# Two expert stages: each f32 product as three products of rounded parts, in one unrolled block

## The chip, the core and the metric

The kernel runs on one core of a Trainium2 chip. The metric is the device time of one execution, in microseconds (us). The core has five engines with a queue each: TensorE (PE, matrix products; PEld is its weight load), VectorE (DVE), ScalarE (ACT), GpSimd (POOL) and SyncE (SP, which issues the loads here). They wait for each other only through semaphores. Products land in eight PSUM banks; the other operands lie in SBUF. TensorE's clock is granted at two levels, 1.2 and 2.4 GHz; the profile gives the mean as a share of the higher one.

## The reference, cut to what matters

The model has four gated cross-attention blocks with a feed-forward stage each. Two of the feed-forward stages are mixtures of experts over all 16 x 56 = 896 tokens of width 256. In the second block (f1b here) there are 32 experts with 8 chosen per token, in the fourth (f3b) 8 experts with 2 chosen, and each stage has one shared expert more. All experts are computed for all tokens; an expert that wasn't chosen has the weight 0.

```python
# f1b: wfull is 0 where the expert was not chosen
g = jnp.einsum('th,ehi->tei', t, Wg)
u = jnp.einsum('th,ehi->tei', t, Wu)
act = jax.nn.silu(g) * u
moe = jnp.einsum('tei,te,eih->th', act, wfull, Wd)
shared = jax.nn.silu(t @ Wsg) * (t @ Wsu) @ Wsd
return resid + (moe + shared)
# f3b: the token is scaled before the expert
rin = xf[tok_idx] * sc_sorted[:, None]
h = jax.nn.silu(rin @ w1[e].T) * (rin @ w3[e].T)
out_sorted = out_sorted + m * (h @ w2[e].T)
```

## The kernel before, in words

The program is a row of stages (x0, f0, x1, f1, x2, f2, x3, f3), and inside a stage a row of blocks. A block gives each engine a list of instructions written out by hand. At its end all engines meet at a barrier, and a `reset` clears the stage's semaphores behind another. Only f1b and f3b are touched, both by the function `experts`: f1b is called from `transformer_moe`, f3b from `token_moe`.

A job is one expert and one half of the tokens (448 columns). The tokens stand transposed in `tokT` (width on partitions, in two halves k). `up(n)` makes the gate product a and the up product b: for each of the two banks two f32 products, one per k (line 2829). ScalarE takes Silu of a (line 2876); VectorE scales b by the expert's weight for each token (2860). In f3b VectorE scales a too (2855), before Silu (2871). GpSimd multiplies the two into `act` (2887). `down(n)` multiplies `act` into the two output halves (2837), which stay in four PSUM banks over all experts. TensorE's order is up(n), down(n-1).

The shared expert has a block of its own. Then come rounds of 8 experts in f1b (4 in f3b): all but the last round in a loop with a register (`Fori`), where SP loads the next round's experts into the same buffers as soon as `down` is through with them. The last block adds the residual to the sums (f1b alone, 2920), copies them out (2938), transposes them back (2928) and adds them, gated, to the running x (2945). Before the first block, one block loads the shared expert and the first round and waits for the shared one; SP issues all of these loads in it.

The banks of a and b rotate through four (`bank_of`): job n takes banks 2n and 2n+1, modulo 4, and may overwrite one when the engine that read it two jobs earlier has signalled `copied`.

## Time and profile before

| | us |
|---|---|
| median of 3 runs | 4922.49 (4909.76 to 4930.6) |
| profiled execution | 4918.62 |
| its span | 4916.8 |
| busy TensorE / VectorE / ScalarE / GpSimd | 4145.4 / 2627.2 / 2014.4 / 1614.0 |
| mean granted clock | 0.911 |
| stage f1b, first load to the next stage | 345.6 |
| stage f3b, first load to the store of the result | 107.2 |

The profile is one execution. Busy times of the engines overlap, so they don't add up to the span, and a matmul's duration includes time in which the next one already runs: the distance from start to start is what a product costs in a row of products. A plain f32 product appears as two matmul records with a weight load each, a product of rounded parts (`F32R`, written fp32r by the profile where an engine makes it) as one. Shapes are partitions x columns. Behind a row's count, `[x <-engine ...]` is how long the engine had stood and what ended the wait; PEq is TensorE's own queue of waits and branches. In the rows of a time line the first two numbers are start and duration in us.

### The profile page before, as it was taken

What the parts mean: (1) busy time and instruction counts of PE and PEld (TensorE: products, weight loads), DVE (VectorE), ACT (ScalarE), POOL (GpSimd) and SP (SyncE); (2) the same over time, 40 slices, a digit from 0 to 9 for tenths busy, and PEclk for the clock granted to TensorE, in tenths of its full rate; (3) what the DMA queues carried; (4) which work ended last, traced back from release to release, by engine and by line L of the source; (5) the groups of instructions that cost most, each with busy time, mean ns of one, the idle gap of its engine ahead of it and who ended that gap; (6) DMA issues with size and microseconds to landing.
All of it is one profiled execution on the core that took longest, in us unless ns stands there. A gap on an engine that the chain in (4) does not pass through costs nothing. (4 is left out here: it accounts for less than half of the span.)

```text
span 4916.8 us, 79350 instructions
## 1 busy us (share of the span) xinstructions
PE 4145.4 (84%) x30154; PEld 3401.5 (69%) x30154; DVE 2627.2 (53%) x5937; ACT 2014.4 (41%) x3336; POOL 1614.0 (33%) x1130
## 2 busy tenths in 40 slices
PE   6999449996868799699999965669999999999967
PEld 5777338885756544377777753359999999999963
DVE  5777554446757411266666662545555555555542
ACT  5777323332212211156555542234444444444421
POOL 3333013332212122111111101446556556556521
PEclk9999659997988899889998988779999999999988
DMA  3333025530000122111111111321001101001002
GB/s 117 99 102 101 26 70 171 162 88 1 1 1 1 58 78 90 38 49 46 47 37 50 43 52 37 85 69 30 30 27 30 31 26 31 30 26 30 27 1 68
DMA packets 168182, 259.20 MB, mean 53 GB/s; under 512 B 75916, under 2 KB 141644, under 8 KB 159036
## 3 DMA queue, kind: packets, MB, share of 16 engines
q1 hardware_dynamic: 167820, 254.25, 17.3%
q8 instruction: 242, 3.96, 0.3%
q14 instruction: 120, 0.98, 0.1%
HBM read 236.25 MB, written 17.98 MB: 52 GB/s over the span
## 5 line engine op out<-in xcount | busy, mean ns | idle before, releaser
L694 DVE CUSTOM_DVE_ANT_0 xh_soft<-xh_s,xh_mask 128x500 f32<-128x500 f32 x768 | 491.1, 675 | 150.6 <-PE xh_s L606 145.8
L616 PEld LDWEIGHTS xh_t<-tables,xh_soft 128*125 128x125 f32 x3072 | 383.0, 197 | 67.2 <-issue 46.1
L858 ACT ACTIVATE xh_probsT<-xh_t 125x512 f32<-125x512 f32 x640 | 339.6, 598 | 219.1 <-PE xh_t L616 218.9
L616 PE MATMUL xh_t<-tables,xh_soft 128*125 128x128 f32 x3072 | 417.8, 291 | 4.9 <-ACT xh_probsT L858 4.2
L851 ACT ACTIVATE xh_soft<-xh_soft,xh_neg_max 128x1500 f32<-128x1500 f32 x256 | 392.6, 1545 | 17.4 <-DVE xh_neg_max L702 17.4
L1312 DVE CUSTOM_DVE_ANT_0 xg_soft<-xg_s,xgw_mask 128x500 f32<-128x500 f32 x384 | 246.6, 677 | 283.3 <-PE xg_s L1222 282.4
L878 POOL TENSOR_TENSOR xh_ctx_low<-xh_ctxT,xh_ctx_high 128x1000 fp32r<-128x1000 f32 x96 | 223.5, 2346 | 519.8 <-ACT xh_ctx_high L838 516.2
L1411 POOL TENSOR_TENSOR xg_soft<-xg_soft,xg_recip 128x1500 f32<-128x1500 f32 x128 | 344.0, 2687 | 10.0
L1366 ACT ACTIVATE xg_soft<-xg_soft,xg_neg_max 128x1500 f32<-128x1500 f32 x128 | 198.1, 1548 | 332.8 <-DVE xg_neg_max L1316 332.8
L1246 PE MATMUL xg_o<-xg_probsT,xg_values 125*128 125x224 f32 x1536 | 303.0, 354 | 6.2 <-ACT xg_probsT L1373 5.3
L1246 PEld LDWEIGHTS xg_o<-xg_probsT,xg_values 125*128 125x128 f32 x1536 | 287.2, 191 | 7.2 <-ACT xg_probsT L1373 5.6
L1187 PE MATMUL xg_s<-xgw_wk_high,xgw_ctx_high 128*125 128x256 f32 x768 | 227.3, 296 | 43.3 <-POOL xgw_ctx_low L1393 25.6
L1296 DVE SCALAR_TENSOR_TENSOR xg_keys_low<-xg_s,column_vectors,xg_keys_high 128x500 fp32r<-128x500 f32 x192 | 133.1, 734 | 225.1 <-ACT xg_keys_high L1352 224.8
L2829 PE MATMUL f1b_s<-f_tokT,f1b_wgu 128*128 128x448 f32 x528 | 214.8, 552 | 28.8 <-PEq L95 28.8
L1199 PE MATMUL xg_s<-xgw_wv_high,xgw_ctx_high 128*125 128x256 f32 x768 | 221.4, 288 | 1.9 <-DVE xg_keys_low L1296 0.4
L1986 POOL TENSOR_SCALAR x_k_exp<-x_k_exp 125x512 f32<-125x512 f32 x96 | 142.8, 1489 | 241.9 <-ACT x_k_exp L1956 241.8
L1187 PE MATMUL xg_s<-xgw_wk_low,xgw_ctx_high 128*125 128x256 f32 x768 | 219.0, 285 | 0.0
L1187 PE MATMUL xg_s<-xgw_wk_high,xgw_ctx_low 128*125 128x256 f32 x768 | 218.9, 285 | 0.0
L1199 PE MATMUL xg_s<-xgw_wv_high,xgw_ctx_low 128*125 128x256 f32 x768 | 216.0, 281 | 0.0
L1199 PE MATMUL xg_s<-xgw_wv_low,xgw_ctx_high 128*125 128x256 f32 x768 | 215.5, 281 | 0.0
L637 PE MATMUL xh_o<-xh_probsT,xh_values 125*32 125x112 f32 x6144 | 197.4, 273 | 6.1 <-ACT xh_probsT L858 4.5
L637 PEld LDWEIGHTS xh_o<-xh_probsT,xh_values 125*32 125x32 f32 x6144 | 151.2, 114 | 70.2 <-issue 68.1
(483 smaller groups left out, 10625.0 us busy)
## 6 DMA issues: line engine op xcount, KB each, us to landing
xh_ctxT<-ctxT SPq DMA_DIRECT2D x32, 1500.0 KB, 7.4
xh_values<-ctx SPq DMA_DIRECT2D x16, 1500.0 KB
x_ctxT<-ctxT SPq DMA_DIRECT2D x16, 1500.0 KB, 22.2
x_ctx_rows<-ctx SPq DMA_DIRECT2D x16, 1500.0 KB
xgw_raw<-ctxT SPq DMA_DIRECT2D x48, 500.0 KB, 4.0
f1b_weight<-f_weights SPq DMA_DIRECT2D x32, 448.0 KB, 4.5
xh_mask<-mask_BxSxS_ff SPq DMA_DIRECT2D x32, 328.1 KB
f1b_wgu<-f_wgu SPq DMA_DIRECT2D x33, 256.0 KB, 2.8
```

What stands on the lines that cost most here:

```text
L616: mm = pe.transpose(bank[0:KC, i * 128:(i + 1) * 128], soft[m % 8][:, n * KC:(n + 1) * KC], ident)
L637: mm = pe.matmul(out, values[b % 2][:, n, 32 * (4 * half + k):32 * (4 * half + k) + 32], moving, start=(n == 0), stop=(n == NKC - 1))
L694: v.tensor_tensor_reduce(soft[m % 8][:, j * THIRD:(j + 1) * THIRD], bank[:, 0:THIRD], add, 1.0, -3.0e38, ALU.add, ALU.max, tops[g % 2][:, ...
L851: a.activation(soft[m % 8][:, :], soft[m % 8][:, :], ACT.Exp, bias=neg_max[:, m % RING:m % RING + 1], accum_out=sums[:, m % RING:m % RING ...
L858: a.activation(probsT[m % 4][:, 4 * q:4 * q + 4, :], bank[0:KC, :].rearrange("p (i n) -> p i n", i=4), ACT.Copy).then_inc(copied, 1)
L878: g.tensor_tensor(ctx_low[b % copies][:, :, cols], ctxT[:, :, cols], whole(ctx_high[b % copies][:, :, cols]), ALU.subtract).then_inc(s["lo ...
L1187: mm = pe.matmul(bank[0:KC, d * 256:(d + 1) * 256], lhsT, rhs, start=(k == 0), stop=(k == len(pairs) - 1))
L1199: mm = pe.matmul(bank[0:KC, d * 256:(d + 1) * 256], lhsT, rhs, start=(k == 0), stop=(k == len(pairs) - 1))
L1246: mm = pe.matmul(out, values[:, k, group * 128:(group + 1) * 128], moving, start=(k == 0), stop=(k == NKC - 1))
L1312: v.tensor_tensor_reduce(soft[m % 3][:, cols], bank[:, 0:THIRD], mask[:, cols], 1.0, -3.0e38, ALU.add, ALU.max, tops[m % 2][:, j:j + 1]).t ...
L1411: g.tensor_tensor(soft[m % 3][:, :], soft[m % 3][:, :], recip[:, r:r + 1].to_broadcast([128, SK]), ALU.mult).then_inc(s["p_ready"], 1)
L2829: mm = pe.matmul(bank[:, 0:HALF], wgu[i][:, k, m * 128:(m + 1) * 128], columns(k, h), start=(k == 0), stop=(k == 1))
```

## The change

Every number that goes into a product is split into two parts: high is the number rounded to the F32R format, low is what is left, rounded again. A product is then high x high + high x low + low x high (`split_parts`, which other stages already use). ScalarE makes the high part with a copy; VectorE makes the low part with a subtraction. The tokens are split once per stage, each expert's weights once, `act` once per job. The weights' parts have three buffers, those of `act` two.

All blocks of a stage become one, with every expert written out; the shared expert comes first. A ring of six buffers takes the experts' loads: SP asks for a slot again when the weights' low parts have been made and the scaled b of the expert's second half is out. TensorE's order is up(n), down(n-2). The banks keep their rotation. The memset of `yT` moves from the loading block into VectorE's list ahead of its first job, the copy out and the transposes follow in the same lists, and the stage has one reset at its end in place of two.

```diff
+    RING, LAG = 6, 2
...
+        order = [count] + list(range(count))
+        jobs = [(x, h) for x in range(count + 1) for h in range(2)]
...
+                for x, e in enumerate(order):
+                    i = x % RING
+                    arrives = s[f"weights_in{i}"]
+                    if x >= RING:
+                        sy.wait_ge(s["wgu_low"], x - RING + 1)
+                        sy.wait_ge(s["wd_low"], x - RING + 1)
+                        sb.copied(sy, ("b", 2 * (x - RING) + 1))
+                    sy.dma_start(wgu[i][:, :, :], wgu_dram[e].rearrange("(k p) n -> p k n", p=128)).then_inc(arrives, 16)
+                    sy.dma_start(wd[i][:, :], wd_dram[e]).then_inc(arrives, 16)
+                    if x:
+                        sy.dma_start(weight[i][:, :], weights_dram[e:e + 1, :].to_broadcast([128, TOKENS])).then_inc(arrives, 16)
...
+                def up(n):
+                    x, h = jobs[n]
+                    pe.wait_ge(s["wgu_low"], x + 1)
...
+                        pairs = [pair for k in range(2) for pair in split_parts(
+                            wgu_high[x % 3][:, k, cols], wgu_low[x % 3][:, k, cols], tok_high[:, k, half], tok_low[:, k, half])]
...
+                def down(n):
+                    x, h = jobs[n]
+                    pe.wait_ge(s["wd_low"], x + 1)
+                    pe.wait_ge(s["act_low"], n + 1)
...
+                pe.wait_ge(s["tok_low"], 2)
+                for n in range(len(jobs) + LAG):
+                    if n < len(jobs):
+                        up(n)
+                    if n >= LAG:
+                        down(n - LAG)
...
+            @block.vector
...
+                wgu_parts(0)
+                for k in range(2):
+                    v.wait_ge(s["tok_high"], k + 1)
+                    v.tensor_tensor(tok_low[:, k, :], token_columns(k), whole(tok_high[:, k, :]), ALU.subtract).then_inc(s["tok_low"], 1)
+                wd_parts(0)
+                v.memset(yT[:, :, :, :, :], 0.0).then_inc(s["padded"], 1)
+                for n, (x, h) in enumerate(jobs):
...
+                    if x < count:
+                        (wd_parts if h else wgu_parts)(x + 1)
+                    if n:
+                        act_parts(n - 1)
+                    if n >= 2:
+                        v.wait_ge(s["act_ready"], n - 1)
+                    if scale_gate and x:
+                        bank, done = sb.get(v, ("a", n))
+                        v.tensor_tensor(a_part[n % 2][:, :], bank[:, 0:HALF], weight[x % RING][:, part], ALU.mult).then_inc(done, 1)
+                    bank, done = sb.get(v, ("b", n))
...
+            @block.scalar
             def _(a):
+                def wgu_parts(x):
+                    arrived(a, x)
+                    if x >= 3:
+                        a.wait_ge(s["down_done"], 2 * (x - 3) + 2)
+                    a.activation(wgu_high[x % 3][:, :, :], wgu[x % RING][:, :, :], ACT.Copy).then_inc(s["wgu_high"], 1)
...
+                def act_parts(n):
+                    a.wait_ge(s["act_ready"], n + 1)
+                    if n >= 2:
+                        a.wait_ge(s["down_done"], n - 1)
+                    a.activation(act_high[n % 2][:, :], act[n % 2][:, :], ACT.Copy).then_inc(s["act_high"], 1)
...
+                for n, (x, h) in enumerate(jobs):
+                    if x < count:
+                        (wd_parts if h else wgu_parts)(x + 1)
+                    if n:
+                        act_parts(n - 1)
...
+            @block.gpsimd
+            def _(g):
+                for n, (x, h) in enumerate(jobs):
+                    g.wait_ge(s["silu_done"], n + 1)
+                    sb.copied(g, ("b", n))
+                    if n >= 2:
+                        g.wait_ge(s["act_low"], n - 1)
```

TensorE in the middle of an f1b round, before: two products into each of the banks s0 and s1 for `up`, then two for `down` of the job before (the first digit of f1b_sum is the output half, the second the half of the tokens; the digit of wgu and wd is the buffer).

```order
L2829 MATMUL f1b_s0<-f1_tokT,f1b_wgu2 128x448 x2
L2829 MATMUL f1b_s1<-f1_tokT,f1b_wgu2 128x448 x2
L2837 MATMUL f1b_sum01<-f1b_act1,f1b_wd1 128x448
L2837 MATMUL f1b_sum11<-f1b_act1,f1b_wd1 128x448
L2829 MATMUL f1b_s2<-f1_tokT,f1b_wgu2 128x448 x2
```

The same place after the change: six products for bank s1, the last rows of an `up`, and the first of a `down`.

```order
L2808 MATMUL f1b_s1<-f1b_tok_high,f1b_wgu_high2 128x448
L2808 MATMUL f1b_s1<-f1b_tok_low,f1b_wgu_high2 128x448
L2808 MATMUL f1b_s1<-f1b_tok_high,f1b_wgu_low2 128x448
L2819 MATMUL f1b_sum00<-f1b_act_high0,f1b_wd_high1 128x448
L2819 MATMUL f1b_sum00<-f1b_act_low0,f1b_wd_high1 128x448
L2819 MATMUL f1b_sum00<-f1b_act_high0,f1b_wd_low1 128x448
```

The three rows of s1 stand there twice, once for each k. A job had 4 + 2 f32 products and has 12 + 6 of rounded parts; `down` now belongs to the job two back and uses the expert before (buffers 1, not 2).

VectorE in f1b had one instruction a job, the scaled b:

```order
L2860 TENSOR_TENSOR f1b_b_part0<-f1b_s1,f1b_weight3 128x448
L2860 TENSOR_TENSOR f1b_b_part1<-f1b_s3,f1b_weight3 128x448
L2860 TENSOR_TENSOR f1b_b_part0<-f1b_s1,f1b_weight4 128x448
L2860 TENSOR_TENSOR f1b_b_part1<-f1b_s3,f1b_weight4 128x448
L2860 TENSOR_TENSOR f1b_b_part0<-f1b_s1,f1b_weight5 128x448
```

It now has three: a low part of the next expert's weights, the low part of the job before, and the scaled b.

```order
L2850 TENSOR_TENSOR f1b_wgu_low2<-f1b_wgu5,f1b_wgu_high2 128x512
L2859 TENSOR_TENSOR f1b_act_low1<-f1b_act1,f1b_act_high1 128x448
L2882 TENSOR_TENSOR f1b_b_part0<-f1b_s1,f1b_weight4 128x448
L2855 TENSOR_TENSOR f1b_wd_low2<-f1b_wd5,f1b_wd_high2 128x256
L2859 TENSOR_TENSOR f1b_act_low0<-f1b_act0,f1b_act_high0 128x448
L2882 TENSOR_TENSOR f1b_b_part1<-f1b_s3,f1b_weight4 128x448
```

So b of a job stands in VectorE's queue behind the low part of the job before it, which it didn't before. ScalarE's queue has the same pattern: a high part of the weights, the high part of the job before, then Silu.

## Rows read from the trace of the kernel before

**Rows 1.** Stretch; busy PE, PEld, DVE, ACT, POOL; granted clock; DMA share, GB/s

```profile
1698.89:2044.53 345.64, 312.67 (x840) 157.40 (x840) 46.18 (x75) 38.98 (x71) 74.46 (x66) 0.96 0.26 80
...
1804.85:1808.00 3.15, 3.15 (x5) 1.51 (x6) 0.00 (x0) 0.32 (x1) 0.00 (x0) 0.60 0.38 138
...
4804.77:4911.98 107.21, 89.96 (x232) 44.18 (x232) 26.21 (x43) 13.44 (x23) 20.32 (x18) 0.91 0.21 68
```

**Rows 2.** Groups by line, stage f1b: shapes, count | busy, mean ns | idle before

```profile
L2887 POOL TENSOR_TENSOR f1b_act<-f1b_a_part,f1b_b_part 128x448 f32<-128x448 f32 x66 | 74.5, 1128 | 266.7 <-DVE f1b_b_part L2860 233.8 <-DVE f1b_b_part L2862 32.9
...
L2860 DVE TENSOR_TENSOR f1b_b_part<-f1b_s,f1b_weight 128x448 f32<-128x448 f32 x64 | 39.9, 624 | 266.1 <-PE f1b_s L2829 266.1
L2876 ACT ACTIVATE f1b_a_part<-f1b_s 128x448 f32<-128x448 f32 x66 | 35.8, 543 | 276.9 <-PE f1b_s L2829 276.9
```

**Rows 3.** Time line of TensorE, both stages: start, duration, work, wait before

```profile
1714.91 8.84 PE L2829 MATMUL f1b_s<-f_tokT,f1b_wgu 128*128 128x448 f32 x16 [18.85 <-PEq L95]
...
1892.09 3.17 PE L2829 MATMUL f1b_s<-f_tokT,f1b_wgu 128*128 128x448 f32 x8
...
1950.72 3.17 PE L2829 MATMUL f1b_s<-f_tokT,f1b_wgu 128*128 128x448 f32 x8
...
1960.38 5.14 PE L2829 MATMUL f1b_s<-f_tokT,f1b_wgu 128*128 128x448 f32 x13 [2.75 <-PEq L95]
...
2031.77 1.77 PE L2837 MATMUL f1b_sum<-f1b_act,f1b_wd 128*128 128x448 f32 x4 [0.47 <-POOL f1b_act L2887]
2034.28 3.80 PE L2920 MATMUL f1b_sum<-tables,f_residual 128*128 128x112 f32 x32 [0.74 <-PEq L95]
...
4903.81 1.77 PE L2837 MATMUL f3b_sum<-f3b_act,f3b_wd 128*128 128x448 f32 x4 [0.47 <-POOL f3b_act L2887]
```

**Rows 4.** Time line of TensorE's weight loads, products of rounded parts, 500 columns

```profile
2095.86 0.19 PEld L552 LDWEIGHTS xh_s<-xh_ctx_high,xh_wkvT_high 128*128 128x128 f32 x1
...
2097.67 0.19 PEld L552 LDWEIGHTS xh_s<-xh_ctx_high,xh_wkvT_low 128*128 128x128 f32 x1
```

**Rows 5.** Groups by line, rounding and subtraction in other stages

```profile
L1927 ACT ACTIVATE x_wk_high<-x_wkvT 128x512 fp32r<-128x512 f32 x1 | 0.6, 629 | 7.6 <-DMA x_wkvT<-x_WkvT 7.6
L1935 ACT ACTIVATE x_high<-x_ctxT 128x1000 fp32r<-128x1000 f32 x48 | 49.3, 1029 | 39.0 <-DMA x_ctxT<-ctxT 39.0
...
L1840 DVE TENSOR_TENSOR x_wk_low<-x_wkvT,x_wk_high 128x512 fp32r<-128x512 f32 x1 | 0.7, 691 | 4.6 <-ACT x_wk_high L1927 4.6
...
L1907 DVE TENSOR_TENSOR x_low<-x_ctxT,x_high 128x1000 fp32r<-128x1000 f32 x48 | 57.5, 1200 | 32.1 <-ACT x_high L1935 32.1
```

**Rows 6.** Time line of VectorE and GpSimd, stage f1a, where they meet

```profile
1129.14 0.69 DVE L2484 TENSOR_TENSOR f1a_by_sin<-f1a_raw,tables 64x512 f32<-64x512 f32 x1
1129.14 1.82 POOL L2639 TENSOR_TENSOR f1a_by_sin<-f1a_raw,tables 64x512 f32<-64x512 f32 x1 [1.38 <-ACT f1a_raw L2585]
...
1132.34 1.26 POOL L2639 TENSOR_TENSOR f1a_by_sin<-f1a_raw,tables 64x512 f32<-64x512 f32 x1 [1.37 <-ACT f1a_raw L2585]
1132.34 1.80 DVE L2484 TENSOR_TENSOR f1a_by_sin<-f1a_raw,tables 64x512 f32<-64x512 f32 x1
```

**Rows 7.** Groups by line, VectorE with one operand in PSUM

```profile
L694 DVE CUSTOM_DVE_ANT_0 xh_soft<-xh_s,xh_mask 128x500 f32<-128x500 f32 x768 | 491.1, 675 | 150.6 <-PE xh_s L606 145.8
```

**Rows 8.** Time line, hand-overs between VectorE and GpSimd

```profile
1689.72 0.15 DVE L2467 TENSOR_SCALAR f1a_ms<-f1a_ms 128x1 f32<-128x1 f32 x1 [0.16 <-ACT f1a_junk L2605]
1690.00 0.55 POOL L2632 TENSOR_TENSOR f1a_h_rstd<-f1a_ms,minus_half 128x1 f32<-128x1 f32 x1 [27.81 <-DVE f1a_ms L2467]
...
1690.59 0.35 DVE L2472 TENSOR_SCALAR f1a_h_row<-f1a_x,f1a_h_rstd 128x256 f32<-128x256 f32 x1 [0.72 <-POOL f1a_h_rstd L2632]
```

**Rows 9.** DMA issues from 1698 to 1700.5 us: count, KB each, us to landing

```profile
f1b_wd<-f_wd SPq DMA_DIRECT2D x2, 128.0 KB, 3.6
```

**Rows 10.** Time line of VectorE, end of f1b

```profile
2039.62 3.23 DVE L2945 SCALAR_TENSOR_TENSOR x_all<-f1b_s,tanh_gates,x_all 128x256 f32<-128x256 f32 x8 [9.17 <-PE f1b_s L2928]
```

**Rows 11.** Groups by line, ScalarE's table loads at Silu

```profile
L2876 ACT ACT_TABLE_LOAD x2 | 2.6, 1283 | 29.6 <-PEq L95 29.6
```

More of the change, by code:

```diff
@@ L2767, in experts @@
         act = [st.sb(f"act{i}", [128, HALF]) for i in range(2)]
+        act_high, act_low = ([st.sb(f"{n}{i}", [128, HALF], F32R) for i in range(2)] for n in ("act_high", "act_low"))
         yT = st.sb("yT", [128, 2, PAIRS, 2, SLOT])
[L2770 to L2781 removed]
@@ new lines, in experts, with arrived, token_columns @@
+        order = [count] + list(range(count))
+        jobs = [(x, h) for x in range(count + 1) for h in range(2)]
+        for n in range(len(jobs)):
+            sb.number(("a", n), ("b", n))
+        sb.number(*[("y", i) for i in range(PAIRS)])
+        def arrived(eng, x):
+            eng.wait_ge(s[f"weights_in{x % RING}"], 16 * sum(2 if e == 0 else 3 for e in range(x % RING, x + 1, RING)))
+        def token_columns(k):
+            return tokT[:, k, :, :, :].rearrange("p t b q -> p (t b q)")
@@ L2892, in _ @@
             def _(sy):
-                load_expert(sy, SHARED, count, False, s["load"])
-                for i in range(per):
-                    load_expert(sy, i, i, True, s[f"weights_in{i}"])
-                sy.wait_ge(s["load"], 16 * 2)
-            @block.vector
-            def _(v):
-                v.memset(yT[:, :, :, :, :], 0.0).then_inc(s["padded"], 1)
-        st.reset()
-        expert_block([SHARED], True, False)
-        rounds, slots = count // per, list(range(per))
-        LOAD = 16 * 3
@@ L2906, in experts @@
-        with nc.Fori(0, rounds - 1) as r:
-            expert_block(slots, False, False, (r + 1) * LOAD, (r + 1) * per)
-        expert_block(slots, False, residual is None, rounds * LOAD)
-        sb.number(*[("y", i) for i in range(PAIRS)])
-        with nc.Block() as block:
+                for x, e in enumerate(order):
[9 more added lines that the diff above has]
+                        sy.dma_start(weight[i][:, :], weights_dram[e:e + 1, :].to_broadcast([128, TOKENS])).then_inc(arrives, 16)
@@ new lines, in down @@
+                def down(n):
+                    x, h = jobs[n]
+                    pe.wait_ge(s["wd_low"], x + 1)
+                    pe.wait_ge(s["act_low"], n + 1)
+                    for o in range(2):
+                        cols = slice(o * 128, (o + 1) * 128)
+                        pairs = split_parts(wd_high[x % 3][:, cols], wd_low[x % 3][:, cols], act_high[n % 2][:, :], act_low[n % 2][:, :])
+                        for k, (lhsT, rhs) in enumerate(pairs):
+                            mm = pe.matmul(sums[o][h][:, 0:HALF], lhsT, rhs, start=(x == 0 and k == 0),
+                                           stop=(residual is None and x == count and k == 2), skip_group_check=True)
+                    mm.then_inc(s["down_done"], 1)
@@ new lines, in _ @@
+                for k in range(2):
+                    a.activation(tok_high[:, k, :], token_columns(k), ACT.Copy).then_inc(s["tok_high"], 1)
+                wgu_parts(0)
+                wd_parts(0)
+                for n, (x, h) in enumerate(jobs):
[3 more added lines that the diff above has]
+                        act_parts(n - 1)
+                    if scale_gate and x:
+                        sb.copied(a, ("a", n))
+                        a.activation(a_part[n % 2][:, :], a_part[n % 2][:, :], ACT.Silu).then_inc(s["silu_done"], 1)
+                    else:
+                        bank, done = sb.get(a, ("a", n))
+                        if n >= 2:
+                            a.wait_ge(s["act_ready"], n - 1)
+                        a.activation(a_part[n % 2][:, :], bank[:, 0:HALF], ACT.Silu).then_inc(done, 1)
+                        sb.copied(a, ("a", n))
+                        a.sem_inc(s["silu_done"], 1)
```

166 lines of the change are left out of this document (49 added, 117 removed).

## The prediction

> **What bounds the two stages now.** I read the busy times by stretch first, to see how much of the span the change can touch. The two expert stages, f1b and f3b, last 345.6 and 107.2 us from their first load to the end of their output, 9% of the span [rows 1]. Then the groups by line: VectorE, ScalarE and GpSimd spend 0.62, 0.54 and 1.13 us on a job (one half of the tokens for one expert) [rows 2], so none of them is near the limit. Then TensorE in order of time: 13 jobs lie between 1892.09 and 1950.72, 4.51 us each, with no idle time inside [rows 3]. Inside a round the limit is TensorE's rate alone: 12 matmul records a job (4 f32 products of the way up and 2 down, two records each), 0.376 us a record. Around the rounds it is waiting: TensorE starts 16.0 us after the stage's first load, and after a round it stands 2.75 us in its queue [rows 3]. From the first load to the end of the last product down: f1b 2031.77 + 1.77 - 1698.89 = 334.7 us; f3b 4903.81 + 1.77 - 4804.77 = 100.8 us [rows 1, 3].
>
> **Part 1, the products.** Each f32 product becomes three products of rounded parts: 12 up and 6 down, 18 a job, 1188 in f1b (66 jobs) and 324 in f3b (18 jobs). The kernel already runs such products with 500 columns: eight steps from 2095.86 to 2097.67 make 0.226 us each [rows 4]. By columns, 448 of them cost 0.203 us, so TensorE needs 18 x 0.203 = 3.65 us a job, 0.86 less than now. Bounds: the f32 record that stands now has the same 448 columns twice, half of 0.376 is 0.188 (3.38 us a job); the other end is the 500-column product's own 0.226 (4.07). I take 0.203, since the row is of the same kind of product.
>
> The Trainium skill speaks here too (TensorE: Matmul & The Clock Gate, section Back-to-back issue gap): N columns over 2.4 GHz plus 2.5 ns, which is 211 ns for 500 columns. The trace's 226 disagrees, so the trace's price stays; by the page a job would be 18 x 0.189 = 3.40 us and the sum 16 us less, 4799, the third rival's time.
>
> **Part 2, splitting on the other engines.** ScalarE gets a rounding copy of each activation half (448 columns) and of each expert's weights (512 and 256); VectorE gets the subtraction for each. ScalarE's 512 columns take 0.63 us and 1000 take 1.03, VectorE's 0.69 and 1.20 [rows 5]. Along the line between: ScalarE 0.58 for 448 and 0.42 for 256, VectorE 0.62 and 0.42. Busy time a job: ScalarE 0.54 + 0.58 + (0.63 + 0.42)/2 = 1.65, VectorE 0.62 + 0.62 + 0.56 = 1.80 (f3b 2.4), GpSimd 1.13. All are below 3.65, so as sums they hide behind TensorE. As a chain they barely do. VectorE's order is now weights' low part, activations' low part of the job before, then the scaled b. So b(n) waits for low(n-1), which waits for ScalarE's high(n-1), which waits for GpSimd's product(n-1), which waits for b(n-1). Hand-overs cost 0.13 from VectorE to GpSimd, 0.04 from GpSimd to VectorE [rows 8]; I use 0.04 for the others. One turn: 0.62 + 0.13 + 1.13 + 0.04 + 0.58 + 0.04 + 0.62 + 0.04 = 3.20 us.
>
> Into this turn comes a collision. A VectorE operation on two SBUF tensors that started with a GpSimd one at 1132.34 took 1.80 us instead of 0.69: it stood until the other's 1.26 were nearly over. At 1129.14 VectorE came first, and GpSimd's took 1.82 [rows 6]. With one operand in PSUM VectorE kept 0.675 us on average over 768 operations, beside GpSimd's work of that stage [rows 7]. So the new subtractions exclude GpSimd's product, and the scaling of a and b doesn't. In odd jobs the 256-column weight subtraction is ready first and holds GpSimd off until 0.46 after b(n-1) instead of 0.13: 3.53. In even jobs, if the 512-column one goes first, 0.73 instead of 0.13: 3.80; if GpSimd goes first, the subtraction fills most of ScalarE's time: 3.27. Mean 3.40 to 3.67, a tie with TensorE's 3.65. The extra lag of one job on the way down leaves TensorE a whole job of slack against a late low part, so I take 3.65 for f1b.
>
> On this the Trainium skill (GPSIMD Engine Reference, section 1 Specifications) says that GpSimd shares its SBUF interfaces with VectorE and contends with instructions on two SBUF inputs. The trace agrees by the 1.80 against 0.69. Without that rule the turn would be 3.20, TensorE would decide by itself, and the sum would stay.
>
> In f3b the turn also holds the scaling of a, 0.62 + 0.03, and Silu now ends with b, so the weights' rounding comes late, GpSimd goes first and the weight subtraction adds about 0.07 in every second job: 3.88 us, over TensorE's 3.65. There VectorE's turn decides.
>
> **Part 3, one block.** The start: the first expert's second load is issued 0.5 us in and lands 3.6 us later [rows 9], 4.1; rounding 0.67, subtraction 0.70, then two token subtractions of 896 columns, 1.09 each: TensorE starts at 7.7 us instead of 16.0. The 26 and 14 loads that SP now issues before it meets the barrier lie beside the work. The clock's slow start stays: the first 16 records took 8.84 us instead of 6.2 [rows 3], 2.7 lost, and I keep 2.7. Four waits between blocks in f1b (the 2.75 us, the last product's wait for GpSimd and the slow clock behind some of them, granted 0.60 at 1804.85 [rows 1]) and two in f3b go. At the end TensorE waits once for the last low part: 0.2 + 0.62 + 1.26 + 0.62 + 0.66 + 0.04 = 3.4 after the last way up, less two products down of 1.2 each: 1.0. The barrier before the output, 0.74 at 2034.28 in f1b, goes in both stages [rows 3], and one of two resets behind it (from 2039.62 + 3.23 to the next stage at 2044.53 is 1.68 for both [rows 1, 10]), 0.8. The ring's loads cost nothing as long as they come: a slot is asked for about eight jobs (28 us) before its use, and a load took 3.6 us to land; were the cover gone, a late load would stop ScalarE's rounding and then everything.
>
> **Sum.** f1b: 7.7 + 1188 x 0.2027 + 2.7 + 1.0 + 0.2 = 252.4 instead of 334.7: 82.3 saved. f3b: b(1) ends at 7.7 + 24 x 0.2027 + 2.7 + 0.8 = 16.1, 16 turns of 3.88 are 62.1, and 4.0 follow (product, high, low, down): 82.2 instead of 100.8: 18.6. Barriers and resets 2 x 1.54 = 3.1. Together 104 us. The profiled execution took 4918.6 us, 3.9 below the median shown, well under what can be told: 4815 us.
>
> **Rivals.**
> The forecast: TensorE decides in f1b, VectorE's turn in f3b. 0.60; its own range is 4807 (half-way to the third rival) to 4830 (hand-overs of 0.08 make the turns 0.16 longer, over TensorE's by up to 0.18 in f1b: 64 x 0.18 + 16 x 0.16 = 14).
> The chain decides in both. If the weights' rounding also falls into the turn (ScalarE busy when it is wanted), 0.52 more a job: 4.19 in f1b and 4.40 in f3b, 64 x 0.54 + 16 x 0.52 = 43: 4858 at the most, 4836 half-way. For it: the tie. Against it: ScalarE's silu(n-1) is over before b(n-1), so the rounding can run under GpSimd's 1.13. 0.23.
> TensorE's parts are as fast as half an f32 record and GpSimd wins its collisions: 3.40 a job in f1b, 66 x 0.25 = 16 less: 4799. For it: the same columns at 0.188 now. Against it: rows 4. 0.13.
> The other side: TensorE's short waits for the chain lower its clock, in the middle of the block. At 1.2 GHz products take twice as long, 7.3 us a job: f1b +241, f3b 18 x 3.4 = +61. That eats the 104 from a third of both stages at the low level; all of it gives 5117. For it: 0.60 granted over the 3 us behind the standstill that ends at 1804.85 [rows 1]. Against it: the new block has no standstill of that size after its start. 0.03.
> The change doesn't do what it says: products of rounded parts at the f32 price, 18 x 0.75 = 13.5 us a job, 66 x 9.9 + 18 x 9.6 more, some 5640 us. Rows 4 show one record each at 0.226. 0.01. A reload of ScalarE's table between Copy and Silu (1.28 us, twice a job) would be as bad; the stages load it once each now, though Copy follows Silu at the end [rows 11], and I leave it inside this 0.01.
>
> **Numbers.** What can be told here is about 0.5%, 25 us. The first three cases are all faster by more than that: 0.95 after a little off the second; same 0.01; slower 0.04. The range is 4795 to 4850: from just under the third case to most of the second, with the bound of 0.226 a product (66 x 0.42 = +28, 4843) inside.
>
> **What would show it.** Products of 448 columns 0.20 apart; jobs 3.65 apart in f1b and 3.9 in f3b, where TensorE's idle is put down to VectorE's low part; the first product 7.7 us after the first load; VectorE's weight subtractions stretched above 0.69 and GpSimd's product above 1.13 where they meet; granted clock 1.00 inside the block; no table load inside it. It is wrong if jobs in f1b are over 4 us apart, if SP's loads are waited for, or if the clock falls inside the block.

## The result, and the profile after

The changed kernel takes 4799.8 us, median of 4 runs (4798.9 to 4811.7), against 4916.1 for the kernel before (4 runs). The ratio is 0.977, 95% interval 0.9735 to 0.980. The forecast was 4815 with a range of 4795 to 4850. A repeat of the same kernel (below) gave 0.979 (0.977 to 0.9805); the two intervals overlap.

The two profiled executions took 4918.6 and 4799.0 us, 119.6 apart. Cut at the first load of each expert stage and at the end of its last product down, they differ as follows (us; before from [rows 1, 3, 10], the pieces of the prediction's sum beside it):

| piece | before | after | saved | forecast |
|---|---|---|---|---|
| f1b, first load to last product down | 334.7 | 255.6 | 79.1 | 82.3 |
| f1b, from there to the next stage | 11.0 | 9.6 | 1.4 | 1.5 |
| f3b, first load to last product down | 100.8 | 77.8 | 23.0 | 18.6 |
| f3b, from there to the end | 11.2 | 10.9 | 0.4 | 1.5 |
| all else (untouched code) | 4459.1 | 4443.4 | 15.7 | 0 |

The change's own part is 103.9 us, against 104 forecast; cut in the same way, the repeat's trace gives 102.4. The other 15.7 us lie in code that is the same in both kernels: 12.3 ahead of f1b, whose first load came at 1698.89 before [rows 1] and 1686.55 after, and 3.4 between the two stages. The repeat tests whether that belongs to the change.

The busy times by stretch of the changed kernel, to hold against [rows 1] (the stretch, its length, then busy time and count of each engine, the granted clock, DMA):

```profile
1686.00:1697.50 11.50, 4.28 (x12) 3.85 (x13) 5.34 (x6) 5.50 (x8) 0.00 (x0) 0.50 0.82 257
1760.00:1810.00 50.00, 50.00 (x244) 45.42 (x243) 23.06 (x41) 21.41 (x42) 16.01 (x14) 1.00 0.37 121
1910.00:1942.00 32.00, 31.05 (x151) 27.92 (x150) 12.95 (x23) 10.71 (x22) 9.36 (x8) 1.00 0.00 1
4740.00:4760.00 20.00, 20.00 (x101) 18.53 (x100) 15.94 (x24) 8.28 (x17) 5.78 (x5) 1.00 0.12 42
4780.00:4792.40 12.40, 6.79 (x29) 5.37 (x28) 5.79 (x12) 3.49 (x7) 1.13 (x1) 0.77 0.00 0
```

TensorE is busy without a gap inside both stages at a granted clock of 1.00 (2.4 GHz), up to the last ways down; it is slow over its start, 0.50 to 1697.5, and at the end of f3b, 0.77. VectorE fills 46% of its time in f1b and 80% in f3b.

One turn of the chain in f1b, in order of time (start, length, engine, line, what it does, and in brackets the idle time before it with what ended that):

```profile
1799.68 0.62 DVE L2882 TENSOR_TENSOR f1b_b_part<-f1b_s,f1b_weight 128x448 f32<-128x448 f32 x1 [0.53 <-PE f1b_s L2808]
1800.22 0.42 DVE L2855 TENSOR_TENSOR f1b_wd_low<-f1b_wd,f1b_wd_high 128x256 fp32r<-128x256 f32 x1
1800.44 1.21 POOL L2945 TENSOR_TENSOR f1b_act<-f1b_a_part,f1b_b_part 128x448 f32<-128x448 f32 x1 [2.57 <-issue]
1801.68 0.58 ACT L2906 ACTIVATE f1b_act_high<-f1b_act 128x448 fp32r<-128x448 f32 x1 [2.23 <-POOL f1b_act L2945]
1802.29 0.63 DVE L2859 TENSOR_TENSOR f1b_act_low<-f1b_act,f1b_act_high 128x448 fp32r<-128x448 f32 x1 [1.65 <-ACT f1b_act_high L2906]
1803.40 0.62 DVE L2882 TENSOR_TENSOR f1b_b_part<-f1b_s,f1b_weight 128x448 f32<-128x448 f32 x1 [0.48 <-PE f1b_s L2808]
```

From b to b 3.72 us, and the last row waits 0.48 for TensorE: the chain is early, TensorE decides. Its own rows, the same product of two jobs that follow each other, are 18 products apart, first in f1b, then in f3b:

```profile
1800.03 0.37 PE L2819 MATMUL f1b_sum<-f1b_act_high,f1b_wd_high 128*128 128x448 f32 x1
...
1803.75 0.37 PE L2819 MATMUL f1b_sum<-f1b_act_high,f1b_wd_high 128*128 128x448 f32 x1
```
```profile
4742.95 0.36 PE L2819 MATMUL f3b_sum<-f3b_act_high,f3b_wd_high 128*128 128x448 f32 x1
...
4746.60 0.36 PE L2819 MATMUL f3b_sum<-f3b_act_high,f3b_wd_high 128*128 128x448 f32 x1
```

That makes 3.72 / 18 = 0.2067 us a product in f1b and 3.65 / 18 = 0.203 in f3b (0.2027 in the mean of the stage). One turn in f3b:

```profile
4745.03 0.62 DVE L2882 TENSOR_TENSOR f3b_b_part<-f3b_s,f3b_weight 128x448 f32<-128x448 f32 x1
4745.80 1.16 POOL L2945 TENSOR_TENSOR f3b_act<-f3b_a_part,f3b_b_part 128x448 f32<-128x448 f32 x1 [2.50 <-ACT f3b_a_part L2919]
4746.35 1.16 DVE L2850 TENSOR_TENSOR f3b_wgu_low<-f3b_wgu,f3b_wgu_high 128x512 fp32r<-128x512 f32 x1 [0.71 <-ACT f3b_wgu_high L2897]
4747.00 0.58 ACT L2906 ACTIVATE f3b_act_high<-f3b_act 128x448 fp32r<-128x448 f32 x1 [0.75 <-POOL f3b_act L2945]
4747.61 0.63 DVE L2859 TENSOR_TENSOR f3b_act_low<-f3b_act,f3b_act_high 128x448 fp32r<-128x448 f32 x1
4748.15 0.62 DVE L2879 TENSOR_TENSOR f3b_a_part<-f3b_s,f3b_weight 128x448 f32<-128x448 f32 x1
4748.69 0.61 DVE L2882 TENSOR_TENSOR f3b_b_part<-f3b_s,f3b_weight 128x448 f32<-128x448 f32 x1
```

Here b follows b after 3.66, nothing in the turn waits for TensorE, and TensorE does not wait either until its last two ways down:

```profile
4715.33 0.74 PE L2808 MATMUL f3b_s<-f3b_tok_high,f3b_wgu_high 128*128 128x448 f32 x1 [9.51 <-DVE f3b_tok_low L2864]
...
4781.28 0.44 PE L2819 MATMUL f3b_sum<-f3b_act_high,f3b_wd_high 128*128 128x448 f32 x1 [1.09 <-DVE f3b_act_low L2859]
...
4784.91 0.44 PE L2819 MATMUL f3b_sum<-f3b_act_high,f3b_wd_high 128*128 128x448 f32 x1 [2.15 <-DVE f3b_act_low L2859]
```

So in f3b the chain (3.65 to 3.66) and TensorE (18 x 0.2027 = 3.65) are equal to 0.01 us. A trace alone can't say by how much either could be late; the experiments take one of them away.

### The profile page after: what moved, and what is told of

It is laid out like the page before. It is cut to its first block and busy times, and to the rows that moved or that the text cites. A ratio compares the mean times of both kernels' runs of the same rounds, so it can differ in the third digit from the quotient of the medians.

```text
span 4797.2 us, 80542 instructions
## 1 busy us (share of the span) xinstructions
PE 4052.9 (84%) x30658; PEld 3482.3 (73%) x30658; DVE 2726.3 (57%) x6109; ACT 2103.0 (44%) x3508; POOL 1622.0 (34%) x1130
## 5 line engine op out<-in xcount | busy, mean ns | idle before, releaser
L1231 PEld LDWEIGHTS xg_t<-tables,xg_soft 128*125 128x125 f32 x1536 | 187.1, 187 | 10.1 <-issue 0.4
```

## The experiments

**What each part of the change gives.** The block, the ring and the lag, with f32 products:

```
-  pairs = [pair for k in range(2) for pair in split_parts(
-      wgu_high[x % 3][:, k, cols], wgu_low[x % 3][:, k, cols], tok_high[:, k, half], tok_low[:, k, half])]
+  pairs = [(wgu[x % RING][:, k, cols], token_columns(k)[:, half]) for k in range(2)]
...
-  pairs = split_parts(wd_high[x % 3][:, cols], wd_low[x % 3][:, cols], act_high[n % 2][:, :], act_low[n % 2][:, :])
+  pairs = [(wd[x % RING][:, cols], act[n % 2][:, :])]
```

The rounding copies and the subtractions go with them; where the ring, `up` and GpSimd waited for these, they wait for the loads or the ways down.

> The one unrolled block, the ring of six and the lag of two stay; the products are f32 as before, and nothing is split into parts. Theory (the two edits add up): jobs 12 x 0.376 = 4.51 us apart, first product 4.2 us after the first load, 2.7 lost to the slow clock at the start, a tail of 0.4: f1b 4.2 + 2.7 + 66 x 4.51 + 0.4 = 305 us to the end of the last way down (before 334.7, changed 255.6), f3b 88.5 (before 100.8, changed 77.8). Total 60 us over the changed kernel, 0.987 of the kernel before. Rival one (all of the gain is in the products; without them the standstills between rounds come back as other waits): f1b 330 or more, f3b 98 or more, within 0.3% of the kernel before. Rival two (the block gives most): f1b under 285.

Measured 4868.0 us, median of 4, ratio 0.991 (0.989 to 0.993), where 0.987 was expected; the stages came out close to the theory. GpSimd's first products in f1b are 3.0 and 3.9 apart, then 4.51 each, and the last one starts 300.1 us after the first load; with its 1.13 and 1.77 for the products down the stage is 303 us (305 expected), f3b in the same way 87 (88.5). TensorE has no gap:

```profile
1740.00:1860.00 120.00, 120.00 (x321) 60.70 (x320) 16.53 (x27) 14.69 (x27) 30.04 (x27) 1.00 0.30 97
```

So block, ring and lag give 32 us in f1b and 14 in f3b, and the parts another 47 and 9 on top of them; no standstill comes back as another wait. What the parts would give inside the old blocks was not run.

**How near the chain is to TensorE.** Take TensorE's load away:

```
-      wgu_high[x % 3][:, k, cols], wgu_low[x % 3][:, k, cols], tok_high[:, k, half], tok_low[:, k, half])]
+      wgu_high[x % 3][:, k, cols], wgu_low[x % 3][:, k, cols], tok_high[:, k, half], tok_low[:, k, half])[:1]]
...
-  pairs = split_parts(wd_high[x % 3][:, cols], wd_low[x % 3][:, cols], act_high[n % 2][:, :], act_low[n % 2][:, :])
+  pairs = split_parts(wd_high[x % 3][:, cols], wd_low[x % 3][:, cols], act_high[n % 2][:, :], act_low[n % 2][:, :])[:1]
```

> Each result is made of one product of the rounded high parts; the two products with a low part are left out, the splitting stays as it is. TensorE's need falls from 18 to 6 products a job, 6 x 0.207 = 1.24 us, so the spacing of jobs is what the other engines' chain needs by itself. Theory of the prediction (chain of 3.20 us plus collisions of VectorE's two-SBUF subtractions with GpSimd): f1b jobs 3.2 to 3.7 us apart, in the mean 3.4, so that TensorE's 3.72 was close above it: f1b about 255.6 - 66 x 0.3 = 236 us; f3b 3.88 apart by the prediction. Second theory, from the changed kernel's trace (VectorE operations queued behind one another start 0.54 apart, so f3b's turn is 0.77 + 1.18 + 0.61 + 0.54 + 0.54 = 3.64): f3b jobs stay at 3.6 and the stage at 77 us, a tie with TensorE. Rival (the chain had slack everywhere, collisions cost nothing): f1b 3.15 and f3b below 3.4 in every job. On the clock: the rival of the prediction with a falling clock expects a granted clock well under 1.00 with TensorE busy for only a third of each job; the forecast says nothing here.

Measured 4765.6 us (one run). GpSimd's products start 3.11 apart in f1b (alternately 3.08 and 3.13) and 3.63 in f3b. Rows of f1b, the last two where the 512-column weight subtraction meets the product, and two stretches:

```profile
1801.49 1.20 POOL L2945 TENSOR_TENSOR f1b_act<-f1b_a_part,f1b_b_part 128x448 f32<-128x448 f32 x1 [1.94 <-DVE f1b_act_low L2859]
...
1804.62 1.14 POOL L2945 TENSOR_TENSOR f1b_act<-f1b_a_part,f1b_b_part 128x448 f32<-128x448 f32 x1 [1.94 <-DVE f1b_act_low L2859]
1804.63 1.68 DVE L2850 TENSOR_TENSOR f1b_wgu_low<-f1b_wgu,f1b_wgu_high 128x512 fp32r<-128x512 f32 x1
```
```profile
1800.00:1850.00 50.00, 33.96 (x96) 24.48 (x96) 34.83 (x50) 24.83 (x50) 18.74 (x16) 0.69 0.45 137
4720.00:4749.00 29.00, 19.02 (x45) 12.93 (x43) 20.32 (x31) 11.59 (x23) 9.13 (x8) 0.50 0.00 1
```

The second theory holds for f3b, the rival of a slack chain for f1b: free of TensorE (no row of VectorE waits for it here) the chain takes 3.11 there, not 3.40 to 3.67. The exclusion is seen (1.68 instead of 0.69), but GpSimd is first by 0.01 us, and VectorE's stretched operation ends under GpSimd's product and ScalarE's rounding: this meeting costs nothing, the next product comes 3.08 later. The 0.05 come in the other jobs, where the 256-column subtraction starts 0.22 ahead and GpSimd takes 1.20 instead of 1.14. And the clock: here TensorE stands in every job, and the granted clock was 0.69 and 0.50, with TensorE busy for 33.96 of 50 us and 19.02 of 29. A chain that keeps TensorE waiting for a large part of each job did bring the clock down.

**Without the meeting.** In the same reduced kernel the product of the activation's halves goes from GpSimd to VectorE:

```
-  g.tensor_tensor(act[n % 2][:, :], a_part[n % 2][:, :], b_part[n % 2][:, :], ALU.mult).then_inc(s["act_ready"], 1)
+  v.tensor_tensor(act[n % 2][:, :], a_part[n % 2][:, :], b_part[n % 2][:, :], ALU.mult).then_inc(s["act_ready"], 1)
```

> As one_product (the two products with a low part are left out), and the product of the two halves of an activation is made on VectorE instead of GpSimd, so that no subtraction meets GpSimd. In one_product jobs are 3.11 us apart in f1b and 3.63 in f3b. Theory (the turn is a chain, of which GpSimd's product with its hand-overs is 1.95, from b's start 0.75 and the product's own 1.2): the turn becomes 0.62 + 0.05 + 0.65 + 0.04 + 0.58 + 0.04 + 0.54 = 2.5 us in f1b, against a busy sum on VectorE of 2.3, and about 3.1 in f3b, where the product waits for Silu behind the scaling of a. Rival (VectorE's busy time is the limit, not the chain): f1b 2.3 to 2.4 with VectorE busy throughout, f3b 3.0, no idle before any of its operations.

Measured 4718.4 us (one run); the roundings of the activation start 2.53 apart in f1b and 3.07 in f3b, as the theory had it. A turn on VectorE and ScalarE alone is shorter by 0.58 and 0.56, most of it the product itself: VectorE makes it in 0.62 where GpSimd takes 1.15. VectorE still idles:

```profile
1801.00 0.63 DVE L2859 TENSOR_TENSOR f1b_act_low<-f1b_act,f1b_act_high 128x448 fp32r<-128x448 f32 x1 [0.31 <-ACT f1b_act_high L2911]
1801.54 0.62 DVE L2882 TENSOR_TENSOR f1b_b_part<-f1b_s,f1b_weight 128x448 f32<-128x448 f32 x1
1802.25 0.62 DVE L2889 TENSOR_TENSOR f1b_act<-f1b_a_part,f1b_b_part 128x448 f32<-128x448 f32 x1
```

**What the second job of lag is worth.**

```
-  RING, LAG = 6, 2
+  RING, LAG = 6, 1
```

> The way down runs one job behind the way up instead of two. From b's bank being full to the next use of its low part TensorE now has one job's work less: 3.72 us in f1b and 3.65 in f3b. Theory: the chain from a full bank to the low part is 0.76 + 1.21 + 0.61 + 0.63 = 3.2 us in the changed kernel's trace, so where it meets no weight subtraction it fits, and where it does (up to 0.6 more) TensorE waits about 0.1 to 0.3 in every second job: f1b 0 to 10 us longer, f3b 0 to 5, total within 15 us of the changed kernel. Rival (the second job of lag is what keeps TensorE fed): waits of 0.5 us or more in every job, f1b +33 or more, f3b +9 or more, total over +40. A third (clock): short waits in every job lower the granted clock below 1.00 in f1b, and the stage takes 100 us more or over.

Measured 4819.0 us (one run), 19 over the changed kernel's median, where the theory had 15 at the most. In f1b GpSimd's products are 3.83 apart in the mean (4.06, 3.72, 3.93, 3.64 in turn) instead of 3.72, and the last product down starts 264.9 us after the first load instead of 255.2: the theory's upper end. At an equal price of a product it is a little over it: the steps without a wait were 0.2043 in the mean here and 0.2067 in the changed kernel (see the two prices below), so the lag's own share is some 12 us, an estimate. In f3b the last product down starts at 78.8 instead of 77.5, which shows nothing: the unaltered kernel's repeat has 78.9. The mechanism differs a little from what I wrote: here the weight subtraction starts first and GpSimd pays.

```profile
1800.57 0.68 DVE L2850 TENSOR_TENSOR f1b_wgu_low<-f1b_wgu,f1b_wgu_high 128x512 fp32r<-128x512 f32 x1
1800.79 1.48 POOL L2945 TENSOR_TENSOR f1b_act<-f1b_a_part,f1b_b_part 128x448 f32<-128x448 f32 x1 [2.79 <-issue]
```
```profile
1750.00:1950.00 200.00, 197.85 (x940) 174.48 (x941) 89.00 (x156) 81.93 (x155) 69.56 (x52) 1.00 0.31 93
```

TensorE's short waits in every other job (0.28 to 0.35 us each, by the spacing of its products) leave the granted clock at 1.00.

**Two prices of one product.** The product took 0.2067 us in f1b and 0.2027 in f3b of the changed kernel (means over the stage; where an expectation says 0.2025, it is this second price). First the place of the tiles:

```
+  st.sb("pad", [128, 32 if name == "f1b" else 82304 // 4])
   wgu = [st.sb(f"wgu{i}", [128, 2, 2 * 128]) for i in range(RING)]
```

> The changed kernel with a pad in front of the stage's tiles in SBUF: 128 bytes a partition in f1b, 82304 in f3b, which puts f3b's tiles at the places that f1b's had in the changed kernel. Nothing else changes. In the changed kernel the same 448-column product took 0.2067 us in f1b and 0.2025 in f3b, both at granted clock 1.00. Theory (the place of the operands in SBUF sets it): f3b goes to 0.2067, f3b's jobs to 3.72 (stage + 1.3 us); f1b to 0.2025 if it is the place modulo 256 bytes, else it stays. Rival (it is what the other engines do beside it: in f1b ScalarE reads the bank of a, in f3b VectorE): both stay as they were, 0.2067 and 0.2025. The total is within 6 us of the changed kernel either way.

Measured 4795.7 us (one run): 0.2027 throughout f1b and in f3b, which now has the places that f1b had. Neither theory: f3b did not take f1b's price with f1b's places, and f1b changed although its neighbours' work did not. Then the kernel unaltered:

> The changed kernel once more, unaltered. Two readings of its first trace are put to the test. First: of the 119.6 us between the two profiled executions only 103.9 lie in f1b and f3b (80.5 and 23.4, from the first load to the next stage or the end); 12.3 lie ahead of f1b and 3.4 between the two stages, in code that the change doesn't touch. Theory (variation from one execution to the next): f1b's first load comes somewhere between 1686 and 1699 us again, not tied to the kernel, and f1b and f3b keep their lengths within 6 us; the ratio to before comes out near 0.978 (104 + a few us). Rival (the change speeds up other stages too): f1b's first load within 2 us of 1686.6 and the ratio near 0.9757 (119.6 us). Second: the product took 0.2067 us through all of f1b and 0.2025 through f3b, and in the kernels with moved tiles and with a lag of one each rate appeared in either stage. Theory (one of two rates is fallen into where TensorE starts or waits, and kept until the next wait): the repeat may show either, f1b's jobs 3.72 or 3.65, nothing between. Rival (the place of the tiles fixes it): 3.72 in f1b and 3.65 in f3b again.

Measured 4806.3 us, median of 5, ratio 0.979 (0.977 to 0.9805). f1b's first load came at 1690.69, and over the twelve traces of this case it lies between 1686.55 and 1701.12, on code that is the same in all of them. So the 12.3 us are variation. The 3.4 between the stages are within it too: from f1b's last product down to f3b's first load it took 2766.4 us in the changed kernel and 2771.6 in f32_products, on the same code from there on. About 5 of the 12.3 arise early in the stage x0 (VectorE's 600th operation starts at 282.4 before and 277.6 after). Busy times there, before first, then after:

```profile
60.00:150.00 90.00, 84.86 (x1028) 65.70 (x1025) 68.49 (x209) 65.85 (x109) 30.80 (x20) 0.91 0.34 97
150.00:250.00 100.00, 94.76 (x1188) 73.63 (x1186) 73.73 (x232) 76.25 (x122) 30.34 (x19) 0.91 0.35 101
```
```profile
60.00:150.00 90.00, 84.34 (x1112) 65.50 (x1100) 71.55 (x225) 70.89 (x115) 30.87 (x20) 0.98 0.36 106
150.00:250.00 100.00, 94.36 (x1238) 73.16 (x1238) 78.42 (x249) 78.28 (x128) 34.22 (x23) 1.00 0.35 106
```

On the same code the granted clock was 0.91 in one execution and 0.98 to 1.00 in the other; why is open. The two prices appeared again as 0.207 in f1b and 0.203 in f3b, as the rival says, but the later kernels show either price in either stage, so the place does not fix it; what does stays open (last section).

**The start.** VectorE's order:

```
-  wgu_parts(0)
+  v.memset(yT[:, :, :, :, :], 0.0).then_inc(s["padded"], 1)
   for k in range(2):
       ...
+  wgu_parts(0)
   wd_parts(0)
-  v.memset(yT[:, :, :, :, :], 0.0).then_inc(s["padded"], 1)
```

> VectorE's order at the start of each expert stage is changed: zeros for the output first (1.76 us, while ScalarE rounds the tokens), then the two token subtractions, then the first expert's weights. Theory: in the changed kernel TensorE's first product waits for the token subtractions, which stand behind the weights' one, 6.65 us after the first load in f1b and 6.80 in f3b; now both token subtractions are over at 1.8 + 2.1 = 3.9, the weights are rounded at 4.1 and subtracted by 4.8: first product 4.8 us after the first load, 1.9 us sooner in each stage, both stages shorter by that. Rival (the start is bound by the loads, or the zeros push everything back): first product no sooner than 6.5.

Measured 4803.5 us (one run): the first product 4.96 us after the first load in f1b instead of 6.67 (1693.22 - 1686.55), 1.7 us sooner; in f3b 4.9 instead of 6.8. f1b's last product down starts at 249.5; moved_tiles, which had the same price of a product (0.2027), had it at 250.3. So half of the gain goes: fifteen products instead of ten now run 0.373 apart, since the clock comes up hardly sooner (1708.88, 10.7 us after the first load; 1697.73, 11.2, in the changed kernel). In f3b GpSimd's first product starts 10.8 us after the first load instead of 11.7 to 12.3, and the last product down at 77.4, against 79.0 in moved_tiles and 78.9 in the repeat, so 1.5 sooner. The changed kernel's first trace has 77.5 there, but only because its last six products still ran at the upper clock; in the other three traces they came 0.373 apart. One trace of f3b is thus good to 1.5 us only. Then with dummy products ahead:

```
+  for _ in range(3):
+      pe.matmul(sb.tiles[3][:, 0:HALF], ident, token_columns(0)[:, 0:HALF], start=True, stop=True)
   pe.wait_ge(s["tok_low"], 2)
```

> As parts_order, and TensorE gets three f32 products of the identity and the tokens (six records of 448 columns, 0.75 us each at the slow clock, 4.5 us) at the very start of each expert stage, into a bank that is overwritten later; nothing reads them. Theory: the granted clock comes up while TensorE would stand idle, so the first real product, 4.8 us after the first load, already runs 0.2067 from the next (in the changed kernel eleven steps in f1b and eight in f3b are 0.37): 1.9 us in f1b and 1.3 in f3b beside parts_order's 1.9 each, 7 us in total, 0.15% under the changed kernel. Rival (the clock counts from the real products on, or the dummies delay them): no gain over parts_order, 3.8 us in total. Either is under what a comparison of times can tell; the stages' lengths in the trace tell it.

Measured 4798.1 us, median of 5 (4790.6 to 4810.2), beside the repeat's 4806.3 in the same runs; of these 8.2 us the stages of the two traces show 4.2 (3.2 in f1b, 1.0 in f3b). The clock does come up under the dummies:

```profile
1701.27 4.43 PE L2824 MATMUL f1b_s<-f_tokT,tables 128*128 128x448 f32 x6 [2.98 <-PEq L95]
1706.08 0.44 PE L2808 MATMUL f1b_s<-f1b_tok_high,f1b_wgu_high 128*128 128x448 f32 x1 [0.37 <-DVE f1b_wgu_low L2852]
1706.36 0.36 PE L2808 MATMUL f1b_s<-f1b_tok_low,f1b_wgu_high 128*128 128x448 f32 x1
1706.56 0.37 PE L2808 MATMUL f1b_s<-f1b_tok_high,f1b_wgu_low 128*128 128x448 f32 x1
```

f1b's last product down starts at 251.7, 3.5 sooner than in the changed kernel at the same price of a product (3.8 expected). f3b's starts at 77.9: nothing gained over parts_order's 77.4. What holds f3b is in this trace:

```profile
4727.70 0.63 ACT L2899 ACTIVATE f3b_wgu_high<-f3b_wgu 128x512 fp32r<-128x512 f32 x1 [4.41 <-DMA f3b_weight<-f_weights]
4728.35 1.28 ACT L2926 ACT_TABLE_LOAD   x1
4728.37 0.69 DVE L2852 TENSOR_TENSOR f3b_wgu_low<-f3b_wgu,f3b_wgu_high 128x512 fp32r<-128x512 f32 x1 [4.24 <-ACT f3b_wgu_high L2899]
4728.98 0.62 DVE L2886 COPY f3b_b_part<-f3b_s 128x448 f32<-128x448 f32 x1
4729.65 0.54 ACT L2926 ACTIVATE f3b_a_part<-f3b_s 128x448 f32<-128x448 f32 x1
4730.31 1.15 POOL L2947 TENSOR_TENSOR f3b_act<-f3b_a_part,f3b_b_part 128x448 f32<-128x448 f32 x1 [21.31 <-ACTq L2928]
```

The products of job 0 are done by 4726.6, but its Silu and its b stand in both queues behind the weights of expert 1, whose loads land 8.7 us into the stage. To test it, those weights go behind the job in jobs 0 and 1:

```
-  if x < count:
+  if x < count and n >= 2:
       (wd_parts if h else wgu_parts)(x + 1)
...
+  if n < 2:
+      (wd_parts if h else wgu_parts)(x + 1)
```

> As quick_start, and in the first two jobs of a stage ScalarE and VectorE round and split the next expert's weights behind their own work on the job instead of ahead of it. In quick_start f1b gained 3.5 us and f3b nothing over the changed kernel. Theory (in f3b the chain paces the jobs from the first on, and the chain starts late because job 0's Silu and b stand in their queues behind the weights of expert 1, whose loads land 8.4 us after the stage's first): GpSimd's first product starts 8.3 us after the first load instead of 11.3 to 12.3, and f3b's last product down ends 3 us sooner, at 75 instead of 78; f1b, which TensorE paces, stays at quick_start's length (to 0.5 us, at the same one of the two rates). Rival (the chain is not what paces f3b; TensorE's rate is): f3b within 0.7 us of quick_start's.

Measured 4794.4 us (one run). GpSimd's first and last product in f3b, then the last one of quick_start:

```profile
4716.22 1.16 POOL L2951 TENSOR_TENSOR f3b_act<-f3b_a_part,f3b_b_part 128x448 f32<-128x448 f32 x1 [18.41 <-DVE f3b_b_part L2886]
...
4777.84 1.13 POOL L2951 TENSOR_TENSOR f3b_act<-f3b_a_part,f3b_b_part 128x448 f32<-128x448 f32 x1 [2.49 <-ACT f3b_a_part L2923]
```
```profile
4792.39 1.13 POOL L2947 TENSOR_TENSOR f3b_act<-f3b_a_part,f3b_b_part 128x448 f32<-128x448 f32 x1 [2.49 <-ACT f3b_a_part L2921]
```

GpSimd starts 8.43 us after the first load (4716.22 - 4707.79) instead of 11.3 and comes to its last product at 70.0 instead of 73.4, and f3b's last product down starts at 73.7 instead of 77.9: the theory, by 4.2 us. Of these 3.4 are the chain; the rest are the last six products, 0.20 apart here and 0.373 in quick_start. TensorE's first product starts at the same 4.95 in both, and its price rose to 0.2067 in quick_start without moving the jobs, 3.65 apart in both. So the chain paced f3b, from its first job. f1b's last product down starts at 246.8, 4.9 sooner than in quick_start, all of it the lower price of a product: TensorE paces f1b, and late weights give nothing there.

**All of it together**, with GpSimd's product on VectorE, as in one_vector, and all three products of parts:

> As late_weights, and the product of the two halves of an activation is made on VectorE instead of GpSimd, with all three products of parts on TensorE. In one_vector the chain needed 2.53 us a job in f1b and 3.07 in f3b, so now TensorE should pace both stages. Theory: first product 5.0 us after the first load, 1188 products of 0.2067 or 0.2025 in f1b and 324 in f3b, no wait at the end in f1b and under 0.5 in f3b (in the changed kernel 1.0 and 3.2): last product down ends at 251 (246 at the lower rate) instead of 255.6 in f1b and at 72.5 (71) instead of 77.8 in f3b; 10 to 16 us under the changed kernel, 0.2 to 0.3%. Rival (VectorE becomes the limit where it also scales a and b: busy 3.0 of 3.65 in f3b with waits for Silu in between): f3b 75 or more, TensorE waiting for the low parts inside the stage.

Measured 4786.1 us, median of 5 (4782.1 to 4788.5), ratio to before 0.9751 (0.9736 to 0.9765). Against the changed kernel no more than an estimate stands, since they ran apart: 0.4% under the repeat (4786.1 to 4806.3, with the kernel before at 4907.7 and 4907.6 beside them). The stages show it: first product at 4.95, last product down from 246.3 in f1b (at 0.2027; the 246 of the theory is its end) and 72.9 in f3b (at 0.2067). In f3b VectorE now waits for TensorE, and TensorE at its last way down only 0.32 us:

```profile
4772.08 0.62 DVE L2884 TENSOR_TENSOR f3b_b_part<-f3b_s,f3b_weight 128x448 f32<-128x448 f32 x1 [0.54 <-PE f3b_s L2808]
4772.79 0.62 DVE L2891 TENSOR_TENSOR f3b_act<-f3b_a_part,f3b_b_part 128x448 f32<-128x448 f32 x1
4774.06 0.63 DVE L2861 TENSOR_TENSOR f3b_act_low<-f3b_act,f3b_act_high 128x448 fp32r<-128x448 f32 x1 [0.65 <-ACT f3b_act_high L2915]
4774.84 0.44 PE L2819 MATMUL f3b_sum<-f3b_act_high,f3b_wd_high 128*128 128x448 f32 x1 [0.32 <-DVE f3b_act_low L2861]
```

## Why the prediction was right, and where it was not

**The sum.** Right to 0.1 us in the touched stages (103.9 and 104), by luck: f1b gave 3.2 less than forecast, f3b 4.4 more, the ends 1.2 less, and they cancelled. The repeat's 102.4 shows how much of that agreement is chance. The total, a median of 4799.8, lies in the range but below the forecast case's own 4807 to 4830, at the third rival's 4799. It isn't that rival: its price of 0.188 a product did not come (0.2067 and 0.2027). The distance to 4815 lies in untouched code, which varies: 15.7 us between the two profiled executions; in the repeat's series the medians are 101 us apart (4907.6 and 4806.3).

**The product's price** was mis-sized in f1b. I scaled the 500-column product by columns to 0.2027; f3b ran at just that, f1b at 0.2067, 1188 x 0.0040 = 4.8 us more than forecast. The Trainium skill's rule (TensorE: Matmul & The Clock Gate, Back-to-back issue gap) would give 0.189, an estimate from its formula; no trace of this case shows that for these products.

**The start** was better than forecast: 6.67 and 6.80 instead of 7.7. The second load had landed at 3.38 (4711.91 - 4708.53), not 4.1, and the token subtractions took 2.09 for two. The clock's slow start cost less: eleven steps of 0.373 lost 11 x 0.167 = 1.8 us in f1b, eight in f3b 1.4, against 2.7 kept.

**The tail** of f1b was 0.95, forecast 1.0.

**TensorE decides f1b:** right, by a wider margin than the forecast's tie. The step that failed is "Mean 3.40 to 3.67" for the chain with collisions: 3.11 measured with TensorE's load taken away. Where GpSimd isn't stretched the turn is 3.08, not 3.20, since b starts 0.54 after the low part ahead of it in VectorE's queue and not 0.66. Both meetings I priced at 3.53 and 3.80 turn out well: the 256-column subtraction starts 0.22 us ahead of GpSimd's product and stretches it by 0.06 (1.21 against 1.15), and the 512-column one is late enough for GpSimd to be first. In f1b it is late because ScalarE's rounding waits for the way down that frees its tile:

```profile
1804.63 0.63 ACT L2897 ACTIVATE f1b_wgu_high<-f1b_wgu 128x512 fp32r<-128x512 f32 x1 [1.94 <-PE f1b_sum L2819]
1805.36 0.69 DVE L2850 TENSOR_TENSOR f1b_wgu_low<-f1b_wgu,f1b_wgu_high 128x512 fp32r<-128x512 f32 x1 [1.34 <-ACT f1b_wgu_high L2897]
```

That wait, which the prediction did not mention, puts the subtraction behind GpSimd's product, where it meets nothing. That GpSimd goes first was part of the third rival, and came true. The rule itself (the Trainium skill, GPSIMD Engine Reference, section 1 Specifications) agrees with the traces: 1.67 to 1.68 against 0.69 where they do meet, in f1b of one_product.

**"VectorE's turn decides f3b" at 3.88:** wrong. The turn is 3.63 without TensorE's load, TensorE's need 18 x 0.2027 = 3.65, and jobs came 3.65 apart: a tie. The term that failed is two hand-overs on VectorE itself, from the low part to a and from a to b: of operations that stand in its queue one behind another, each starts 0.54 after the one ahead, not after its whole 0.62 and 0.03 or 0.04 more (4747.61, 4748.15, 4748.69 above). That is 0.23 a turn, and the other terms cancel. Of the 4.4 us that f3b came out shorter, the 16 turns make 3.1 (58.9 instead of 62.1, the first of them still 4.1 long) and the earlier b(1) 1.4 (14.7 instead of 16.1); the last stretch took 0.1 more.

**"The ring's loads cost nothing":** true inside the block, not at its start. In f3b the second expert's loads, 8.4 us after the first, held Silu and b of job 0 by the place of their rounding and splitting in the queues; late_weights shows 3.4 us of the chain and 4.2 of the stage for it. No engine waits for a load after that.

**The end of f3b** gave back 0.4 instead of 1.5: TensorE stood 3.2 us for the last two low parts, the granted clock was 0.77 over this end, and the 16 transposes behind took 3.68 us instead of 2.63.

**The clock rival** did not come, and one_product shows what it would have looked like. **The price rival** (f32's price, a table reload) did not come either: each stage has one table load, at its start, as before.

## What to carry to other kernels

When two engines tie in a forecast, find which one has slack by taking the other's load away in a reduced kernel: here the chain showed its own period of 3.11 us in f1b only then. Place preparation for the next item behind the present item's work in every queue at the start of a stage, where loads are still landing; that gave 4.2 us in f3b, which the chain paces, and nothing in f1b, which TensorE paces. And cut the difference of two profiles at the borders of what was changed before explaining it: here 15.7 of 119.6 us lay in untouched code.
